# Self-attention in strips: an earlier spread of the reciprocals into a second buffer, and later low parts

### What is the reference?

```python
x = x + _L0_attn_ref(_layernorm(x), w_qkv, w_out)

def _L0_attn_ref(x, w_qkv, w_out):
    q, k, v = (x @ w_qkv).reshape(b, s, 3, 16, 32)[:, :, 0 / 1 / 2]
    scores = jnp.einsum('bqhd,bkhd->bhqk', q / sqrt(32), k)
    scores = jnp.where(causal_mask, scores, NEG)
    attn = jax.nn.softmax(scores, axis=-1)
    out = jnp.einsum('bhqk,bkhd->bqhd', attn, v).reshape(b, s, 512)
    return out @ w_out
```

### Which lines change?

In slots after a head: the reciprocals (RINV_LAG) go from 5 to 2 and their spread (WIDE_LAG) from 6 to 3, which is slot 6, 10, 14 and 2 in place of 9, 13, 1 and 5 counted from 0. rinv_wide has two buffers, taken in turn, and the spread waits for the transposing products of two groups before, no longer for those of the group before. The low part of the output (OT_LAG) goes from 9 to 10, behind the high part by one slot; the high part stays at 9 but stands ahead of the evacuations in ScalarE's slot. Job y0 waits for the high part at its start and for the low part only ahead of its third pass, by a new argument of three_pass. The lower parts of the values (PARTS_LAG) stay at 2 slots behind their job for the first half (u) and go from 2 to 4 for the second half (w).

```diff
--- before.py
+++ after.py
@@ -50,11 +50,13 @@
     return rows.rearrange("(t p) n -> p t n", p=P)
 
 
-def three_pass(pe_matmul, out, lhs, rhs, first=True, last=True):
+def three_pass(pe_matmul, out, lhs, rhs, first=True, last=True, before_low=None):
 
     (lh, ll), (rh, rl) = lhs, rhs
     steps = [(a, b) for a, b in zip(lh, rh)] + [(a, b) for a, b in zip(lh, rl)] + [(a, b) for a, b in zip(ll, rh)]
     for i, (a, b) in enumerate(steps):
+        if before_low and i == len(lh) + len(rl):
+            before_low()
         ins = pe_matmul(out, a, b, start=first and i == 0, stop=last and i == len(steps) - 1)
     return ins
 
@@ -93,7 +95,7 @@
         p_part = sb("p_part", [P, NPROB, 2, 3 * P], F16)
         pt = sb("pt", [P, NPT, 2 * 3, P], F16)
         rsum, rinv = sb("rsum", [P, G, TB, HG]), sb("rinv", [P, G, TB, HG])
-        rinv_wide = sb("rinv_wide", [P, TB, HG, HD])
+        rinv_wide = [sb(f"rinv_wide{i}", [P, TB, HG, HD]) for i in range(2)]
         o_sb = [sb(f"a_o_sb{i}", [P, S]) for i in range(2)]
         ot_hi, ot_lo = sb("ot_hi", [P, G, S], F32R), sb("ot_lo", [P, G, S], F32R)
         raw = sb("a_raw", [P, 4, DC, D])
@@ -127,8 +129,8 @@
 
         BANK = {j: i % 3 if i < JOBS - 1 else 1 for i, j in enumerate(ORDER)}
 
-        HI_LAG, LO_LAG, DMA_LAG, RINV_LAG, WIDE_LAG, AV_LAG, R_LAG, ON_LAG, OT_HI_LAG, OT_LAG = 1, 2, 2, 5, 6, 7, 7, 8, 9, 9
-        LO_JOB_LAG, PARTS_LAG = 1, 2
+        HI_LAG, LO_LAG, DMA_LAG, RINV_LAG, WIDE_LAG, AV_LAG, R_LAG, ON_LAG, OT_HI_LAG, OT_LAG = 1, 2, 2, 2, 3, 7, 7, 8, 9, 10
+        LO_JOB_LAG, PARTS_LAG = 1, {"u": 2, "w": 4}
 
         PASSES = ((0, 0), (1, 0), (0, 1), (1, 1), (2, 0))
 
@@ -334,11 +336,11 @@
                 g = group_at(h, WIDE_LAG, n)
                 if g is not None:
                     before = groups_before(h, WIDE_LAG, n)
-                    wait(pool, r_done, before)
+                    wait(pool, r_done, before - 1)
                     pool.sem_inc(tick_pool, 1)
                     pool.wait_ge(rinv_done, before + 1)
                     pool.sem_inc(tick_pool, 1)
-                    nc.gpsimd.tensor_copy(rinv_wide[:], free_ap(rinv[:, g, :, :], 0, [[HG, TB], [1, HG], [0, HD]]))\
+                    nc.gpsimd.tensor_copy(rinv_wide[g % 2][:], free_ap(rinv[:, g, :, :], 0, [[HG, TB], [1, HG], [0, HD]]))\
                         .then_inc(wide_done, 1)
                 g = group_at(h, OT_LAG, n)
                 if g is not None:
@@ -346,9 +348,10 @@
                     pool.sem_inc(tick_pool, 1)
                     nc.gpsimd.tensor_tensor(ot_lo[:, g, :], o_sb[g % 2][:], ot_hi[:, g, :].bitcast(F32),
                                             ALU.subtract).then_inc(ot_done, 1)
-                for j, of in jobs_before(h, PARTS_LAG, n):
-                    if j[0] in "uw":
-                        v_lower_parts(j, of)
+                for half, lag in PARTS_LAG.items():
+                    for j, of in jobs_before(h, lag, n):
+                        if j[0] == half:
+                            v_lower_parts(j, of)
                 if h == 3 and head_at(h, 0, n) is not None and (not isinstance(n, int) or n < B - 1):
                     next_rstd(n + 1)
                 if isinstance(n, int) and n == 0 and h in WO_LATER:
@@ -397,6 +400,12 @@
                         a = nc.scalar.activation(prob[:, e % NPROB, cols], prob[:, e % NPROB, cols], ACT.Exp, scale=-1.0,
                                                  bias=shift[:, e, q:q + 1], accum_out=rsum[:, g, q, j:j + 1])
                     a.then_inc(ex_done, 1)
+                g = group_at(h, OT_HI_LAG, n)
+                if g is not None:
+                    if g == 0 and not (isinstance(n, int) and n < 1):
+                        act.wait_ge(job_done, job_at("y1", n) + 1)
+                    act.wait_ge(on_done, groups_before(h, OT_HI_LAG, n) + 1)
+                    nc.scalar.copy(ot_hi[:, g, :], o_sb[g % 2][:]).then_inc(ot_hi_done, 1)
                 if isinstance(n, int) and n == 0:
                     for piece in SPLIT_LATER.get(h, []):
                         split_hi(piece)
@@ -409,12 +418,6 @@
                     wait(act, ot_done, before - 1)
                     act.wait_ge(r_done, before + 1)
                     nc.scalar.copy(o_sb[g % 2][:], o_ps[:, 1, :]).then_inc(rs_done, 1)
-                g = group_at(h, OT_HI_LAG, n)
-                if g is not None:
-                    if g == 0 and not (isinstance(n, int) and n < 1):
-                        act.wait_ge(job_done, job_at("y1", n) + 1)
-                    act.wait_ge(on_done, groups_before(h, OT_HI_LAG, n) + 1)
-                    nc.scalar.copy(ot_hi[:, g, :], o_sb[g % 2][:]).then_inc(ot_hi_done, 1)
 
             for h in range(H):
                 slot(0, h)
@@ -436,7 +439,7 @@
                 if j == "q0":
                     pe.wait_ge(job_ev, job_at("X1", n) + 1)
                 if j == "y0":
-                    pe.wait_ge(ot_done, n * G)
+                    pe.wait_ge(ot_hi_done, n * G)
                 if isinstance(n, int) and n <= 0 and j[0] in "qkuw" and not (n == 0 and j in NEXT):
                     pe.wait_ge(w_split, PIECES.index(j if j in PIECES else j[0]) + 1)
                 if last_in_bank(j, n):
@@ -452,7 +455,8 @@
                 elif j[0] == "y":
                     m = three_pass(nc.tensor.matmul, b[:, :],
                                    ([ot_hi[:, c, toks] for c in chunks], [ot_lo[:, c, toks] for c in chunks]),
-                                   ([wo_hi[:, c, :] for c in chunks], [wo_lo[:, c, :] for c in chunks]))
+                                   ([wo_hi[:, c, :] for c in chunks], [wo_lo[:, c, :] for c in chunks]),
+                                   before_low=lambda: pe.wait_ge(ot_done, n * G))
                 else:
                     cols = piece_columns(j)[1]
                     m = three_pass(nc.tensor.matmul, b[:, 0:S],
@@ -500,7 +504,7 @@
                 pe.wait_ge(wide_done, before + 1)
                 for q in range(TB):
                     m = nc.tensor.matmul(o_ps[:, 1, q * P:(q + 1) * P],
-                                         rinv_wide[:, q, :, :].rearrange("p j d -> p (j d)"), ident[:],
+                                         rinv_wide[g % 2][:, q, :, :].rearrange("p j d -> p (j d)"), ident[:],
                                          start=True, stop=True)
                 m.then_inc(r_done, 1)
```

### Where does the old version spend its time?

The page is one execution under the profiler, slowest core; times in us unless marked ns, Lnnn a source line. Parts: engine busy times, 40 slices in busy tenths (PEclk is TensorE's granted clock), DMA queues, the critical chain, the costliest instruction groups (busy, mean ns, idle before and its releaser), DMA issues. The chain is left out here.

```text
span 863.9 us, 19090 instructions
## 1 busy us (share of the span) xinstructions
PE 700.5 (81%) x6040; PEld 620.7 (72%) x6041; DVE 507.3 (59%) x1456; ACT 311.4 (36%) x984; POOL 311.7 (36%) x534
## 2 busy tenths in 40 slices
PE   5578787868686869665989999999999998509995
PEld 5468676858576767544878889888898997407884
DVE  4587574757666575542856465554646555554664
ACT  3455363545545454531432323131322324312221
POOL 0565454454646363641610010101010114545662
PEclk9789998989998999976799999999999999758999
DMA  9166463545454444741942131212223124516630
GB/s 345 48 109 84 86 126 79 130 89 121 97 112 97 105 80 88 133 107 51 353 180 98 50 98 49 97 51 94 73 73 98 48 73 141 152 43 203 198 120 24
DMA packets 142885, 95.07 MB, mean 110 GB/s; under 512 B 110846, under 2 KB 115070, under 8 KB 142720
## 3 DMA queue, kind: packets, MB, share of 16 engines
q1 hardware_dynamic: 137184, 82.00, 36.6%
q0 software_dynamic: 5664, 12.61, 4.7%
HBM read 56.14 MB, written 18.77 MB: 87 GB/s over the span
## 5 line engine op out<-in xcount | busy, mean ns | idle before, releaser
L397 ACT ACTIVATE prob<-prob,shift 128x128 f32<-128x128 f32 (+1 forms) x256 | 114.5, 449 | 170.4 <-POOL shift L326 170.4
L58 PE MATMUL b_bank<-w_hi 128*128 128x256 f32 (+1 forms) x576 | 119.9, 331 | 7.2 <-DVE w_lo L1187 7.2
L999 ACT CAST w_hi<-b_bank 128x256 fp32r<-128x256 f32 (+1 forms) x144 | 60.2, 445 | 161.0 <-PE b_bank L58 143.2
L58 PE MATMUL b_bank<-w_lo,w_hi 128*128 128x256 f32 (+1 forms) x576 | 114.8, 322 | 0.0
L58 PE MATMUL b_bank<-w_hi,w_lo 128*128 128x256 f32 (+1 forms) x576 | 114.7, 322 | 0.0
L596 DVE CUSTOM_DVE_ANT_0 prob<-a_s,mask 128x128 f32<-128x128 f32 (+1 forms) x256 | 79.2, 347 | 49.2 <-PE a_s L472 48.9
L604 DVE TENSOR_TENSOR p_part<-prob,p_part 128x384 f16<-128x384 f32 x128 | 79.7, 622 | 42.9 <-POOL p_part L333 42.7
L58 PEld LDWEIGHTS b_bank<-w_hi 128*128 128x128 f32 x576 | 90.1, 196 | 15.7 <-DVE w_lo L1187 7.8
L58 PEld LDWEIGHTS b_bank<-w_lo,w_hi 128*128 128x128 f32 x576 | 90.8, 194 | 8.0
L1187 DVE TENSOR_TENSOR w_lo<-b_bank,w_hi 128x256 fp32r<-128x256 f32 (+1 forms) x144 | 68.4, 508 | 47.4 <-ACT w_hi L999 47.3
L58 PEld LDWEIGHTS b_bank<-w_hi,w_lo 128*128 128x128 f32 x576 | 90.7, 194 | 7.6
(11 more groups left out here) (169 smaller groups left out, 1360.0 us busy)
## 6 DMA issues: line engine op xcount, KB each, us to landing
stage<-in_w SPq DMA_DIRECT2D x8, 1024.0 KB, 5.5
xin<-in_x SPq DMA_DIRECT2D x8, 512.0 KB, 4.1
xr<-in_x SPq DMA_DIRECT2D x8, 512.0 KB, 4.2
x<-xr SPq DMA_DIRECT2D x8, 512.0 KB, 3.2
xin<-x SPq DMA_DIRECT2D x8, 512.0 KB, 4.6
b_cin_t<-in_ctx_t SPq DMA_DIRECT2D x8, 512.0 KB, 3.6
b_cin<-in_ctx SPq DMA_DIRECT2D x8, 512.0 KB, 3.5
xr<-x SPq DMA_DIRECT2D x8, 512.0 KB
```

The costliest lines, as they stand in the source:

```text
L58: ins = pe_matmul(out, a, b, start=first and i == 0, stop=last and i == len(steps) - 1)
L397: a = nc.scalar.activation(prob[:, e % NPROB, cols], prob[:, e % NPROB, cols], ACT.Exp, scale=-1.0, bias=shift[:, e, q:q + 1], accum_out=r ...
L999: nc.scalar.copy(hi, src).then_inc(job_hi, 1)
```

### How long did it take before?

| | before |
|---|---|
| median of 3 runs | 865.14 us (862.89 to 865.21) |
| profiled execution | 865.61 us, span 863.9 us |
| TensorE busy | 700.5 us (81%) |
| VectorE busy | 507.3 us (59%) |
| ScalarE busy | 311.4 us (36%) |
| GpSimd busy | 311.7 us (36%) |
| mean granted TensorE clock | 0.916 |

### What was expected?

TensorE bounds self-attention, and its wait for the spread is the main loss: 865 - 52 (69 less 17 returning) + 3 for a lower clock = 816 us, between 802 and 838.

### Did it help?

Faster: a run takes 7.8% less time than it did.

| | before | after |
|---|---|---|
| median of 4 runs | 864.85 us (862.89 to 865.21) | 796.74 us (796.17 to 799.12) |
| ratio | | 0.9222, 95% interval 0.9198 to 0.9246 |
| span of the profiled execution | 863.9 us | 794.7 us |
| TensorE busy | 700.5 us | 685.9 us |
| mean granted TensorE clock | 0.916 | 0.935 |

The kernel is 68 us faster, more than the forecast 49 us.

What follows compares the result with a forecast made beforehand.

Steps and rivals of the forecast that it cites:

- The bound and the wait: Self-attention: TensorE is the fullest engine, 40.17 of 50 us; its wait for the reciprocals' spread, 69 us, goes nearly whole.
- How much of it comes back: Self-attention: a quarter, 17 of 69 us, returns as waits before scores or output products, VectorE near 80% busy; 52 gained.
- The clock: Self-attention: denser work may lower TensorE's granted clock from 0.97 to the later stages' 0.91, costing some 3 us.
- this loss goes too: Group with output products: spread's transposes take 1.22 us behind the 5.08 us stall, 0.71 behind the 1.59; that loss goes.
- What makes the stall: Self-attention: GpSimd reaches the spread's copy six slots after the group's last head, behind shifts, casts and the low part.
- The chain of maxima: Self-attention: maxima, shifts and exponentials before the next scores shorten to 7.5 us a group, just under TensorE's 8.4.
- its rival's worry: Self-attention: maxima chain takes 9.97 us per group, moved lower parts delay shifts; about 867 us; chances: same 0.04, slower 0.02.

### Why was the prediction wrong?

**The main cause.** The kernel became 7.8% faster because GpSimd no longer holds up TensorE in self-attention. GpSimd works its list in order. The low part of the output stood in the same slot as ScalarE's high part, which comes behind an exponential that needs GpSimd's shift of that slot. GpSimd stood there for 39.1 us in self-attention, and the spread of the reciprocals, three entries behind the low part in its list (five in the group with the output products), came late with it: TensorE waited 68.3 us for it. With the low part put one slot later (and the output products waiting for it only ahead of their third pass), and nothing else changed, the wait fell to 25.3 us and the kernel took 812.82 us: 5.9% of the 7.8%. With the high part's earlier place in ScalarE's slot and the later lower parts of the values on top it was 6.6% (804.89 us; the intervals of these two ratios touch), and with the earlier spread into a second buffer, which ends the wait, 7.8% (796.74 us).

**The bound and the wait: right.** The prediction took TensorE as the bound of self-attention and its wait for the spread as the main loss, 69 us by extrapolation; the profile had 68.3, and it went whole.

**How much of it comes back: the size right, the place not.** The prediction let a quarter of the 69 us return as other waits, before the scores or the output products because VectorE would be near 80% busy, and so took a net 52 us of idle time. VectorE was 79% busy (214.32 of 270.72 us), and TensorE's idle time in self-attention (to the last scores) fell from 70.4 to 16.9 us, by 53.5, where 63.7 us of the wait for the spread had stood. But what came back stands elsewhere and has another cause. In front of the value products TensorE waits 9.2 us for GpSimd's lower parts of the values, where it was 1.0 (up to 1.3 us each). In front of the scores of the filling pipeline an idle time without a releaser in the profile rose from 6.5 to 9.2 us. Behind the last scores the waits for DMA transposes rose from 5.2 to 10.4 us, while 4.6 us of waits for the spread went. That the quarter was about right is in part luck.

**The clock: the step that failed.** The prediction charged 3 us because denser work might lower the granted clock from 0.97 to 0.91. It went the other way. In self-attention the granted clock rose from 0.92 to 0.98 and TensorE's busy time fell by 14.6 us for the same matmuls. With the sign right and this size the sum is 865 - 52 - 15 = 798 us; that is the miss of 19 us nearly whole. The 3 us were not worked out either: TensorE's 268 us of busy time at 0.91 in place of 0.97 would be some 18 us longer, an estimate that takes busy time to go as one over the clock.

The evidence was in the trace of before. The 0.97 is that of one stretch of 50 us; over self-attention the clock was 0.92. And the 0.91 of the later stages, which were read as denser work at a lower clock, is a mean over stretches that say the opposite (of the kernel before: span; PE, PEld, DVE, ACT, POOL; clock; DMA share; GB/s):

```profile
340.00:435.00 95.00, 66.45 (x638) 56.85 (x637) 53.41 (x143) 34.53 (x112) 43.58 (x70) 0.80 0.58 153
435.00:700.00 265.00, 256.63 (x1721) 235.21 (x1722) 143.90 (x367) 74.28 (x169) 21.82 (x35) 0.99 0.24 81
700.00:790.00 90.00, 54.75 (x289) 46.85 (x288) 49.89 (x97) 24.00 (x36) 38.88 (x37) 0.75 0.42 123
```

Where TensorE was 97% busy the clock was 0.99; where it was 70% and 61% busy the clock was 0.80 and 0.75. On the page of the profile the row of the TensorE clock dips again and again in self-attention too. The prediction had seen the slow transposes behind the 5.08 us stall (1.22 us, not 0.71) and wrote that this loss goes too, but put no number on it. By the profile's sums these transposes went from 27.9 to 23.8 us. In the kernel before, the stretches around one such stall read (the stall, the transposes and first product behind it, the rest of the output products in two pieces):

```profile
225.63:231.70 6.07, 1.01 (x41) 0.77 (x40) 4.09 (x17) 3.15 (x11) 3.68 (x9) 0.98 0.37 73
231.70:233.00 1.30, 1.27 (x5) 1.28 (x6) 0.93 (x5) 0.08 (x1) 1.21 (x2) 0.50 0.00 0
233.00:236.00 3.00, 3.00 (x10) 2.34 (x10) 0.56 (x1) 2.22 (x9) 1.89 (x5) 0.68 0.38 75
236.00:239.30 3.30, 3.30 (x15) 2.46 (x14) 1.02 (x2) 0.00 (x0) 0.00 (x0) 1.00 0.26 51
```

0.50 is the level of 1.2 GHz, 1.00 that of 2.4 GHz: the clock fell after TensorE had done 1.01 us of work in 6.07 us, and it rose again while the output products, the widest matmuls of the stage, were running. So the loss fell on the most expensive work. The mean of such a product went from 536 to 426 ns in the first pass, 487 to 406 in the second and 435 to 407 in the third. There are 64 of each pass, and by the profile's sums they took 67.8 us before and 55.5 after, 12.3 less; with the 4.1 us of the transposes this is more than the 14.6 us, as the other matmuls took a little longer.

The Trainium skill says in "TensorE: Matmul & The Clock Gate", section "What's actually happening", that "the default state is throttled, and activity releases the throttle." The trace agrees in direction, 0.92 to 0.98 with less idle time, and in none of the six kernels of the experiments was the clock of self-attention below 0.92. But how full the stage is does not order them: with the early spread alone TensorE was busy for 270.75 of 300.10 us of it, at 0.92, and with the low part's slot alone for 257.38 of 288.17 us, at 0.97. Both had gaps ahead of the output products, two of 0.89 and 1.80 us with the early spread and one of about 2.5 us with the low part's slot; why the first brought the slow clock in each of the steady sequences and the second in one of six stays open.

**What makes the stall: half right.** The prediction named the list (the spread comes behind shifts, casts and the low part) but gave the end of the wait to the spread's three slots, and treated the low part only as relief for the chain of maxima. With the spread moved alone the kernel took 820.62 us (0.9508): part of the wait moved to the front of the output products (14.0 us for the low part), close behind a gap of 0.89 us, the clock still fell there, and TensorE's busy time stayed at 700.6 us. With all but the spread it took 804.89 us (0.9344), with a busy time of 688.4 us. So the two are substitutes for the idle time, and of the two the low part's slot is the one with which the busy time fell. The Trainium skill's "Perfetto Trace Analysis", section "Optimization Strategy", says to find what blocks a gap and then to make that dependency start sooner or complete faster. The runs agree as far as it goes: the spread was the releaser, and moving it alone gave 4.9%. But what made it late was above all another instruction's wait, three entries earlier in the releaser's list, and moving that one gave 5.9%.

**The chain of maxima: not disproved, and close.** The scores of a group wait for VectorE's maxima of the group before. That chain was estimated at 7.5 us a group against TensorE's 8.4. In the kernel after, scores follow scores at 8.32 us in the groups without output products that were read, and no wait of TensorE for the maxima shows. But VectorE's last maxima of one group ended at 181.45 us and the next scores began at 181.94, and in the next group at 189.79 and 190.26: the margin is about 0.5 us. How far the chain would go if TensorE were faster was not tried.

**The moved lower parts of the values.** Those of the second half went from 2 to 4 slots behind their job. The prediction had only its rival's worry that they delay shifts. Put back to their old lag in the finished kernel, they changed nothing: 796.76 against 796.74 us. Whether they help where the spread is still late was not run by itself.

### What carries over to other kernels?

Where a wait's releaser works an in-order list, look at what that engine itself stood for just ahead of the release, before moving the releaser: a step that needs another engine's result of the same slot makes a round trip inside the slot, and one slot of distance can be worth more than the move of the late step (5.9% here for the low part's slot, against 4.9% for the early spread). Price a stall of TensorE with the work behind it: take the busy time of the same matmuls at both levels of the granted clock, and ask which work comes right behind the gap. Take a clock for a forecast from stretches that are each either full or broken by gaps, and not from the mean of a stage. Parts of a change that shorten the same wait are substitutes: do each alone and all but each, and don't add them.

### What did the runs show of the hardware?

The fall of TensorE's clock did not go by the length of one gap. With the spread of each first group alone moved, gaps of 2.22 us before the output products, in two sequences of one execution, were followed once by four products in 2.07 us and once in 1.19 us. With the low part's slot alone, longer gaps of 2.52 to 2.56 us stood in front of the spread's transposes, right ahead of the output products, in five sequences, and all five were followed by four products in 1.18 us. With the spread alone, gaps of 0.89 and 1.80 us with about 1.7 us of work between them were followed by four products in 1.9 to 2.1 us. With all but the spread, six gaps of 1.6 us at the same place were followed once by four products in 2.00 us and five times in 1.16 to 1.18 us. In the kernel after, gaps of 0.86 to 1.31 us in front of the value products of that group went with a granted clock of 1.00 in each of four steady sequences. Whether the moment at which a gap falls or the work around it decides was not settled.
